# Products of ones on TensorE in a graph network's second node stage

**Trace summary.** How to read it: one execution, slowest core, us unless ns; L and a number is a source line. 1 busy time by engine, 2 the same in 40 slices (tenths; PEclk the granted TensorE clock), 3 DMA queues, 4 the chain that set the end, 5 groups by cost and what they waited for, 6 DMA issues and landing times. The chain is left out here.

```text
span 5192.9 us, 98501 instructions
## 1 busy us (share of the span) xinstructions
PE 4044.3 (78%) x23796; PEld 2711.8 (52%) x23797; DVE 4032.1 (78%) x9126; ACT 3185.5 (61%) x12361; POOL 3575.1 (69%) x3468
## 2 busy tenths in 40 slices
PE   4444444445999999999998777777777689999998
PEld 3333333334888888888886432233322245544444
DVE  5667777665988888888897677777777688889888
ACT  0111111113988888888896666666666577778777
POOL 1777777776666665666663477777777677778777
PEclk9777777776999999999999899999999998889988
DMA  9333333333333333333352233333333700000000
GB/s 347 105 116 117 121 118 114 114 117 91 111 104 106 104 106 101 106 105 105 102 100 41 94 105 109 105 105 110 105 105 110 89 8 5 4 4 5 4 5 5
DMA packets 276613, 470.87 MB, mean 91 GB/s; under 512 B 93671, under 2 KB 173800, under 8 KB 276168
## 3 DMA queue, kind: packets, MB, share of 16 engines
q0 software_dynamic: 116816, 245.30, 17.9%
q1 hardware_dynamic: 143800, 186.07, 12.0%
q10 hardware_dynamic: 15552, 34.71, 1.8%
HBM read 373.55 MB, written 92.28 MB: 90 GB/s over the span
## 5 line engine op out<-in xcount | busy, mean ns | idle before, releaser
L1111 POOL DMA_INDIRECT e_u<-u_table,e_rec x928 | 956.6, 1031 | 551.9 <-DVE e_v L1293 308.5
L1782 PE MATMUL m_p_q<-m_q,m_onehot 128*128 128x512 f32 x1856 | 902.0, 634 | 319.4 <-DVE mix_sum L1827 240.7
L1720 POOL DMA_INDIRECT m_q<-x_table,m_rec x928 | 903.2, 973 | 300.6 <-issue 268.9
L743 POOL DMA_INDIRECT records<-b_stage,b_islot x832 | 842.7, 1013 | 363.8 <-issue 250.4
L1782 PEld LDWEIGHTS m_p_q<-m_q,m_onehot 128*128 128x128 f32 x1856 | 354.2, 200 | 866.5 <-issue 699.7
L2087 ACT ACTIVATE f_prod<-f_p_u,f_agg 128x64 f32<-128x64 f32 x3136 | 687.6, 410 | 174.6 <-PE f_p_u L2000 163.8
L1827 DVE TENSOR_TENSOR mix_sum<-mix_sum,m_p_q 128x512 f32 x928 | 635.7, 685 | 161.3 <-DVE mix_sum L1827 43.9
L766 ACT COPY b_stage<-b_features 128x256 f32<-128x256 f32 x208 | 84.3, 405 | 933.5 <-DMA records<-b_stage,b_islot 894.8
L1736 ACT ACTIVATE m_q<-m_q,m_rec 128x160 f32<-128x160 f32 x928 | 320.9, 416 | 401.7 <-DMA m_q<-x_table,m_rec 401.4
L2000 PE MATMUL f_p_u<-f_w,f_x_t 64*128 64x512 f32 x784 | 476.3, 726 | 30.4 <-ACT f_prod L2087 28.5
L1137 PE MATMUL e_p_v<-w1e,e_ea_t 65*128 x1856 | 460.7, 393 | 29.6 <-issue 26.4
(11 more groups left out here) (337 smaller groups left out, 9538.8 us busy)
## 6 DMA issues: line engine op xcount, KB each, us to landing
b_line_b<-edge_lines SPq DMA_DIRECT2D x52, 1024.0 KB
records<-b_pad_rec ACTq DMA_DIRECT2D x1, 33408.0 KB, 123.5
e_rec<-records SPq DMA_DIRECT2D x58, 576.0 KB, 3.9
m_rec<-records SPq DMA_DIRECT2D x58, 576.0 KB, 3.8
b_features<-in_edge_attr_dram SPq DMA_DIRECT2D x207, 128.0 KB
e_u<-u_table,e_rec POOLq DMA_INDIRECT x928
m_q<-x_table,m_rec POOLq DMA_INDIRECT x928
records<-b_stage,b_islot POOLq DMA_INDIRECT x832, 2.2
```

Source lines behind the costliest of these rows:

```text
L743: nc.gpsimd.indirect_dma_start(dram["rec"], bass.IndirectOffsetOnAxis(ap=islot[0:rows, r, j:j + 1], axis=0), stage[0:rows, r, j, :], None) ...
L1111: nc.gpsimd.indirect_dma_start(u[:, r, j, :], None, dram["u"], bass.IndirectOffsetOnAxis(ap=index[:, q, j, R_COL:R_COL + 1], axis=0)).then ...
L1720: nc.gpsimd.indirect_dma_start(q[:, r, j, 0:QROW], None, dram["x1"], bass.IndirectOffsetOnAxis(ap=index[:, g, j, R_COL:R_COL + 1], axis=0))\
L1782: nc.tensor.matmul(p_q[s.slot(SUMS) * T + j][:, :], onehot[:, s.slot(SUMS), j, :], q[:, r, j, Q_X:QEND], start=True, stop=True).then_inc(s ...
```

**Starting point.**

| what | value |
|---|---|
| median of three runs | 5202.66 us (5169.92 to 5212.86) |
| the profiled execution's own time | 5194.72 us |
| its span | 5192.9 us |
| mean granted clock of TensorE | 0.902 |
| busy over the span: TensorE, VectorE, ScalarE, GpSimd | 78%, 78%, 61%, 69% |

**Task.**

```python
agg = segment_sum(msgs, row, num_segments=N)       # N = 6250, 64 scalars + 32 vectors
a0, a1 = _split(agg)
x0, x1 = _split(node_features)
out0 = (einsum('eu,ev,uvw->ew', x0, a0, wu000)
        + INV_SQRT3 * einsum('euk,evk,uvw->ew', x1, a1, wu110)) / sqrt(fan0)
out1 = (einsum('eu,evk,uvw->ewk', x0, a1, wu011)
        + einsum('euk,ev,uvw->ewk', x1, a0, wu101)) / sqrt(fan1)
ud0, ud1 = _lin(x0, x1, lu0, lu1)
x = _layernorm(x + node_features + _merge(out0 + ud0, out1 + ud1))
```

**Modification.** A tile of ones (128 x 512, bf16) is set once by VectorE. In every pipeline step TensorE multiplies a 128 x 128 piece of it with all 512 columns into `p_x`, whose contents have been read by then: two such products stand ahead of the third unit product, and three ahead of the second turn of the outer product. Nothing reads what they write. All other instructions and their order stay.

```diff
+        ones_b, ones_ready = sb("ones_b", [P, 512], BF16), sem("f_ones_ready")
...
+            def keep_warm(s, times):
+
+                engine.wait_ge(at_ready, s.n(1, 1))
+                for _ in range(times):
+                    M(p_x[:, :], ones_b[:, 0:P], ones_b[:, :], start=True, stop=True)
+
+            def warm(lag, times):
+                return [(lag, lambda s: keep_warm(s, times))]
...
-            pipeline(pe, NBLK, 4, units(0, 1) + tables(0, 1) + units(2) + [(0, turn)] + units(3, 4) + tables(2) +
+            pe.wait_ge(ones_ready, 1)
+            pipeline(pe, NBLK, 4, units(0, 1) + tables(0, 1) + warm(1, 2) + units(2) + [(0, turn)] + units(3, 4) + tables(2) +
                      [(0, aggregate)] + tables(3) + [(0, turn_a)] + units(5) + [(2, linear)] + units(6) +
-                     [(1, lambda s: turn_outer(s, 0))] + units(7) + [(1, lambda s: turn_outer(s, 1))])
+                     [(1, lambda s: turn_outer(s, 0))] + units(7) + warm(0, 3) +
+                     [(1, lambda s: turn_outer(s, 1))])
...
+            V.memset(ones_b[:, :], 1.0).then_inc(ones_ready, 1)
```

**Outcome.** The edit saved 0.71% of the run time.

| | before | after |
|---|---|---|
| median in the same comparison (13 runs each) | 5187.31 us | 5150.60 us |
| lowest to highest | 5169.92 to 5212.86 us | 5132.89 to 5170.03 us |
| ratio after to before, 95% interval | | 0.9929 [0.9908, 0.9950] |
| span of the profiled execution | 5192.9 us | 5144.4 us |
| mean granted clock over the span | 0.902 | 0.917 |

The change makes the kernel 0.71% faster, which is 36.7 us by the medians and 26 to 48 us by the interval. (The 5202.66 us that stood ahead of the prediction is the median of the first three of these thirteen runs.) Between the two profiled executions the spans differ by 48.5 us.

What follows compares the result with a forecast made beforehand. The prediction took VectorE to set the node stage's pace at clock 1.00 and TensorE at 0.50. Regaining about 45 to 50 of 70 us of low-clock cost gave 5203 - 48 = 5155 us, range 5122 to 5202.

Steps and rivals of the forecast that it cites:

- VectorE sets the pace at full clock and TensorE at half clock: Node stage: VectorE busy 18.83 of 20 us at clock 1.00, TensorE 20.00 of 20 us at 0.50.
- the products fit into the waits: Per node block: five products, at most 2.8 us, fall where TensorE's loads waited 1.68 and 1.34 us.
- The size of what low clock costs: Node stage: 856 us of VectorE work takes 911 us at 18.8 per 20, so about 70 of 980 us.
- The share of it that comes back: Node stage: filled gaps prevent more than half of the low stretches, about 45 to 50 of 70 us.
- The level: Whole kernel: the forecast time of 5155 us, from a start of 5203 us less 48.
- both gaps would be worth filling: Node block: clock halves after such gaps; filling those of 1.68 and 1.34 us prevents over half the low stretches.
- The way to slower: Node stage: clock falls anyway, about 1.2 us paid in each of 49 blocks, 5262 us; slower by over 1%: 0.08.

Runs made afterwards that it cites:

- ten products: The change with ten instead of five products, four ahead of the third unit product and six ahead of the outer's second turn: 5156.07 us, ratio to before 0.9899.
- the waits alone: The change with all five products left out, keeping the tile of ones, its set and both waits: 5193.63 us, ratio to before 1.0009.

**Why the prediction was right, and which term was off.**

The main cause of the measured 0.71% (5187.31 to 5150.60 us): five products of 512 columns per block, which nothing reads, keep TensorE's clock at its upper level (2.4 GHz) through the node stage, because they fill the two places per block of 128 nodes where TensorE waited for ScalarE. In the profiled executions the granted clock between 4220 and 5100 us rose from 0.90 to 0.99, and the stage took 924.9 instead of 973.5 us from its first to its last turn of node rows. With the products cut to 8 columns each the gain was gone (ratio 1.0130, clock 0.82). With the same five products put behind the linear step, in which TensorE adds up the parts of a block and after which it has no wait, it was gone too (ratio 1.0173, clock 0.88). Over the whole kernel the clock of every timed run with the five products (0.910 to 0.919) lies above that of every timed run of before beside the other kernels (0.889 to 0.909).

Point by point:

- **That VectorE sets the pace at full clock and TensorE at half clock** held. At full clock a block takes 19.03 us before, 19.06 us with five products and 19.11 us with ten, although TensorE has more to do with each product; at half clock TensorE is busy 20.00 of 20 us. But VectorE's pace has short waits in it, of which one, for ScalarE, is 0.71 us per block, and TensorE can lengthen that one: with the five products behind the linear step's sum it was 1.78 us, and a block took 20.11 us.
- **That the products fit into the waits** was right. Five take 0.82 + 0.61 = 1.43 us per block in the trace, half of the bound of 2.8 us that the prediction used, and what they take of the waits shows in the waits alone: ahead of the outer's second turn 1.68 us became 0.60. Behind the linear step's sum, where there is no wait, the same products cost 1.05 us in each block at full clock.
- **The size of what low clock costs** was the term that was mis-sized: 70 us of the stage, where the traces show about 50. The prediction divided VectorE's 856 us of work by 18.8 us per 20 us, the rate of the best rows. With the clock at 1.00 throughout (ten products) VectorE did 808.38 us in 880, which is 18.37 per 20 us. By that rate the same work takes 932 of the 980 us, and low clock costs 48. Most of the difference is a delay that is there at full clock too: once in four blocks a block takes longer, 20.08 us instead of 19.06 with five products (from 4615.76 to 4635.84 us) and 20.57 instead of 19.11 with ten (from 4616.59 to 4637.16 us).
- **The share of it that comes back** was under-sized: "more than half", 45 to 50 of 70 us, where 48.6 us came back in the traces, against 51.7 with ten products (973.5 - 921.8). In the traces nearly all of it came back. That these two errors cancelled is luck: the forecast saving of 48 us equals the trace's. By the timed runs the saving is 36.7 us, and 48 lies at the edge of their 26 to 48 us.
- **The level**, 5155 us against 5150.60, was close by luck as well: the median it started from, 5202.66 us of three runs, was 15 us above that of all thirteen, and the saving was put 11 us above that of the medians.
- **That both gaps would be worth filling** was implied and held. With only the two products ahead of the third unit product the ratio is 0.9985 [0.9952, 1.0019], with only the three ahead of the outer's second turn 0.9981 [0.9951, 1.0011]. Neither is clear of 1, nor of half of the gain (0.9965); with both it is 0.9929 [0.9908, 0.9950], just below either interval. So one gap alone gives less than both, and how much it gives stays open. Each of the one-gap kernels has falls of the clock right behind the gap that it leaves open: in one after a wait of 1.69 us for ScalarE's copy of the outer product, in the other after a wait of 2.63 us for ScalarE's scaling.
- **The way to slower** that the prediction named (the clock falls as before, and the products are paid for) is what the five products did when they stood behind the linear step's sum. The prediction put 59 us on it (1.2 us in each of 49 blocks, where no row gives the 1.2). Measured were 1.05 us per block at full clock, and 5253.05 against 5178.28 us beside it, 75 us in all, with a turn to turn of 1031.4 us.

The Trainium skill, page "TensorE: Matmul & The Clock Gate", section "A second HAM failure mode: psum-queue depth-cycling", says that a matmul stream which cycles through PSUM buffers idles briefly between its groups and can make the clock swing between its two levels, and that what is lost is throughput between the bursts. The trace of before agrees: TensorE's loads wait 1.68 and 1.34 us per block for buffers that ScalarE has not read yet, the clock alternates between 1.00 and 0.50, and at 0.50 VectorE does 7.72 instead of 18.8 us of work in 20.

**What to carry to other kernels.**

Look for short, regular waits of TensorE with the granted clock beside them, in stretches of a few microseconds. If the clock halves behind them, products that nothing reads can hold it up. Here products of 512 columns did and products of 8 columns did not, they did so in the waits and not beside them, and filling both waits of the loop gave more than filling either. Price the low clock against the average pace of the stage at full clock, loop overheads included, not against its best rows, and count as the cost of the products only what sticks out of the waits.

**What the runs showed of the hardware that was not expected.**

- A low stretch can outlast its trigger by far. In the kernel before, TensorE was busy in all 20.00 us from 4400 to 4420 at 0.50; in the next 20 us the clock was 0.96 with the same work. The Trainium skill, page "TensorE: Matmul & The Clock Gate", section "What's actually happening", lists 2.4 GHz as the clock of the busy state; these 20 us at 1.2 GHz with TensorE busy throughout by the profile do not agree, and the measurement decides. What sets their length was not found.
- Products of 8 columns did harm: clock 0.82 and a ratio of 1.0130, where the waits alone gave 0.88 and 1.0009. At full clock their block took 19.05 us, so the loss lies in low stretches. In the timed runs the clock over the whole kernel was 0.877 to 0.891, where before had 0.889 to 0.908. Why narrow products lead to more time at low clock than none stays open.
- ScalarE starts a block's scalings about 1 us late once in four blocks, which is once per turn of the loop that holds four blocks. That delay opens the longest wait of TensorE's loads ahead of the third unit product, 2.43 us in the kernel before against 1.34 us in other blocks. That the loop's turn is its cause was read from the code and the spacing, and not tried.
